# The beginning of a delta-rule attention stage: the first norm beside the weights' loads, no scaled copy of the weights, and the first chunks' preparations on two more banks

### What does this kernel compute?

```
x = x + layernorm(delta(layernorm(x)))            # the stage of the change
x = x + layernorm(ternary_ffn(layernorm(x)))
x = x + layernorm(rope_attention(layernorm(x)))
x = x + layernorm(fp4_ffn(layernorm(x)))

def delta(x):
    q, k, v = (silu(causal_conv4(x @ W.T)) for W in (Wq, Wk, Wv));  q, k = l2norm(q), l2norm(k)   # per head
    beta = sigmoid(x @ Wb.T);  g = -exp(A_log) * softplus(x @ Wa.T + dt_bias)
    def step(S, q_t, k_t, v_t, g_t, b_t):
        S = S * exp(g_t);  u = b_t * (v_t - k_t @ S);  S = S + outer(k_t, u)
        return S, (q_t * dk ** -0.5) @ S
    o = scan(step)
    return (rmsnorm(o) * o_norm_w * silu(x @ Wg.T)) @ Wo.T
```

### Which lines change?

The scaled copy `wf` of the weights is left out: ScalarE scales in the activation that writes `w_hi`, and VectorE in the operation that writes `w_lo`. The weights' loads are issued ahead of the small constants, with `A_log` on a semaphore of its own. The first sequence's norm, root, transposes and cuts move from `begin()` into the first block, between the steps of the split. The second sequence's norm moves on VectorE from behind the coefficients to behind the fifth and the seventh convolution. In `begin()` the turned values and keys of the chunks go to `re_ps` and `qs_ps`, and the differences of a next chunk wait for the exponentials of the chunk before, which read the same banks, not for its scaled values and keys. The first trip's transposes wait for the scaled values of all chunks.

```diff
@@ -367,29 +367,34 @@
         root = s.sb("root", [P, TT * GH], F32)
         nroot = s.sb("nroot", [P, TT * GH], F32)
 
+        B = [s.ps(f"b{k}") for k in range(6)]
+        qs_ps, re_ps = s.ps("qs"), s.ps("recur")
+        ln = LayerNormFront(s, None, ident, half, banks=[re_ps, B[0], B[1], B[2]], x_at=lambda i, t: x_in[:, t, :])
+
         with ExitStack() as prep:
             z = Scope(nc, prep, "dq")
-            stage, wf = z.sb("stage", [P, KC, NW], F32), z.sb("wf", [P, KC, NW], F32)
+            stage = z.sb("stage", [P, KC, NW], F32)
             stage_o, wf_o = z.sb("stage_o", [P, GC, D], F32), z.sb("wf_o", [P, GC, D], F32)
             future_f = z.sb("future", [P, P], F32)
             o_w, a_log = z.sb("o_w", [P, 1], F32), z.sb("a_log", [P, GH], F32)
             w_in = [z.sem(f"w_in{k}") for k in range(KC)]
             wo_in, consts_in, made, cleared = z.sem("wo_in"), z.sem("consts_in"), z.sem("made"), z.sem("cleared")
-            wf_ready, hi_ready, lo_ready, a_ready = z.sem("wf_ready"), z.sem("hi_ready"), z.sem("lo_ready"), z.sem("a_ready")
+            a_in, wf_ready, hi_ready, lo_ready, a_ready = z.sem("a_in"), z.sem("wf_ready"), z.sem("hi_ready"), z.sem("lo_ready"), z.sem("a_ready")
             w_v = a["w_delta"].rearrange("(c p) n -> c p n", p=P)
             small = [(taps[:, :, :], a["taps"]), (mats[:, :, :], a["delta_mats"][0:2].rearrange("n p f -> p n f")),
                      (future_f[:, :], a["delta_mats"][2]), (o_w[:, :], a["o_norm_w"]),
                      (pick[:, :, :, :].rearrange("p j e f -> p (j e f)"), a["delta_pick"]), (cols[:, :], a["delta_cols"]),
-                     (a_log[:, :], a["A_log"].partition_broadcast(P)), (dt_bias[:, :], a["dt_bias"].partition_broadcast(P))]
+                     (dt_bias[:, :], a["dt_bias"].partition_broadcast(P))]
             block = prep.enter_context(nc.Block())
 
             @block.sync
             def _(sp):
                 load_x(sp, 0, x_in, x_loaded)
+                sp.dma_start(a_log[:, :], a["A_log"].partition_broadcast(P)).then_inc(a_in, 16)
+                for k in range(KC):
+                    sp.dma_start(stage[:, k, :], w_v[k]).then_inc(w_in[k], 16)
                 for dst, src in small:
                     sp.dma_start(dst, src).then_inc(consts_in, 16)
-                for k in range(KC):
-                    sp.dma_start(stage[:, k, :], w_v[k]).then_inc(w_in[k], 16)
                 sp.dma_start(stage_o[:, :, :], a["w_o0"].rearrange("(c p) n -> p c n", p=P)).then_inc(wo_in, 16)
 
             @block.gpsimd
@@ -402,32 +407,45 @@
                 pool.wait_ge(made, 3)
                 for e in range(2):
                     pool.memset(head_of[e * GD:(e + 1) * GD, e:e + 1], 1.0).then_inc(made, 1)
+                pool.wait_ge(made, 5)
+                ln.rstd(pool, 0)
+
+            @block.tensor
+            def _(pe):
+                ln.turned.open(pe)
+                ln.transposes(pe, 0)
 
             @block.scalar
             def _(act):
-                act.wait_ge(consts_in, 16 * len(small))
+                ln.hi_cut.open(act)
+                act.wait_ge(a_in, 16)
                 act.activation(neg_a[:, :], a_log[:, :], ACT.Exp).then_inc(a_ready, 1)
                 for k in range(KC):
-                    act.wait_ge(wf_ready, k + 1)
-                    act.activation(w_hi[:, k, :], wf[:, k, :], ACT.Copy).then_inc(hi_ready, 1)
-                act.wait_ge(wf_ready, KC + 1)
+                    act.wait_ge(w_in[k], 16)
+                    act.activation(w_hi[:, k, :], stage[:, k, :], ACT.Copy, scale=WS).then_inc(hi_ready, 1)
+                    if k == 0:
+                        ln.cut_hi(act, 0)
+                act.wait_ge(wf_ready, 1)
                 act.activation(wo_hi[:, :, :], wf_o[:, :, :], ACT.Copy).then_inc(hi_ready, 1)
 
             @block.vector
             def _(dve):
-                for k in range(KC):
-                    dve.wait_ge(w_in[k], 16)
-                    dve.tensor_scalar(wf[:, k, :], stage[:, k, :], WS, None, ALU.mult).then_inc(wf_ready, 1)
-                dve.wait_ge(wo_in, 16)
-                dve.wait_ge(consts_in, 16 * len(small))
-
-                dve.tensor_scalar(wf_o[:, :, :], stage_o[:, :, :], o_w[:, 0:1], WS, ALU.mult, ALU.mult).then_inc(wf_ready, 1)
-                dve.tensor_copy(future[:, :], future_f[:, :]).then_inc(lo_ready, 1)
+                ln.lo_cut.open(dve)
+                dve.wait_ge(x_loaded, 16)
+                ln.normalise(dve, 0)
                 dve.wait_ge(a_ready, 1)
                 dve.tensor_scalar(neg_a[:, :], neg_a[:, :], -1.0, None, ALU.mult).then_inc(lo_ready, 1)
                 for k in range(KC):
                     dve.wait_ge(hi_ready, k + 1)
-                    dve.tensor_tensor(w_lo[:, k, :], wf[:, k, :], w_hi[:, k, :], ALU.subtract).then_inc(lo_ready, 1)
+                    dve.scalar_tensor_tensor(out=w_lo[:, k, :], in0=stage[:, k, :], scalar=WS, in1=w_hi[:, k, :], op0=ALU.mult,
+                                             op1=ALU.subtract).then_inc(lo_ready, 1)
+                    if k == 0:
+                        ln.cut_lo(dve, 0)
+                dve.wait_ge(wo_in, 16)
+                dve.wait_ge(consts_in, 16 * len(small))
+
+                dve.tensor_scalar(wf_o[:, :, :], stage_o[:, :, :], o_w[:, 0:1], WS, ALU.mult, ALU.mult).then_inc(wf_ready, 1)
+                dve.tensor_copy(future[:, :], future_f[:, :]).then_inc(lo_ready, 1)
                 dve.wait_ge(hi_ready, KC + 1)
                 dve.tensor_tensor(wo_lo[:, :, :], wf_o[:, :, :], wo_hi[:, :, :], ALU.subtract).then_inc(lo_ready, 1)
 
@@ -466,9 +484,6 @@
         t1, t2 = decayed[:, 0, :], decayed[:, 1, :]
         U = t1
         S, t3 = s.sb("S", [P, GC, GD], F32), s.sb("t3", [P, GC, GD], F32)
-        B = [s.ps(f"b{k}") for k in range(6)]
-        qs_ps, re_ps = s.ps("qs"), s.ps("recur")
-        ln = LayerNormFront(s, None, ident, half, banks=[re_ps, B[0], B[1], B[2]], x_at=lambda i, t: x_in[:, t, :])
         post = LayerNormPost(s, None, half, tmp=ln.xln, x_at=lambda i, t: x_res[:, t, :])
         SM = GW
         ss_ps = qs_ps[:, SM:SM + 2 * GH * TT].rearrange("p (t h) -> p t h", t=TT)
@@ -618,9 +633,11 @@
                     mm = pe.matmul(gt_ps[e * GD:(e + 1) * GD], ones64[:, :], g[:, :, e:GH:2], start=True, stop=True)
                 mm.then_inc(ev["cum_done"].sem, 1)
 
-            def differences(i, c):
+            def differences(i, c, apart=False):
                 wait(pe, ev["rg_ready"], i, c + 1)
-                if c >= 1:
+                if c >= 1 and apart:
+                    wait(pe, ev["e_ready"], i, 2 * c)
+                elif c >= 1:
                     wait(pe, ev["vn_ready"], i, c)
                     wait(pe, ev["kd_ready"], i, c)
                 for p in range(2):
@@ -645,13 +662,13 @@
             def last_products(i, c, par):
                 products(i, c, par, range(2, NG))
 
-            def turn_values(i, c, par):
+            def turn_values(i, c, par, banks=(B[0], B[1])):
                 wait(pe, ev["e_ready"], i, 2 * c + 2)
                 for k in range(GC):
-                    mm = pe.transpose(B[0][:, toks(k)], v[:, k, toks(c)], ident[:, :])
+                    mm = pe.transpose(banks[0][:, toks(k)], v[:, k, toks(c)], ident[:, :])
                 mm.then_inc(ev["v_turned"].sem, 1)
                 for k in range(GC):
-                    mm = pe.transpose(B[1][:, toks(k)], qk[par][:, GC + k, toks(c)], ident[:, :])
+                    mm = pe.transpose(banks[1][:, toks(k)], qk[par][:, GC + k, toks(c)], ident[:, :])
                 mm.then_inc(ev["k_turned"].sem, 1)
 
             def spread_rows(i):
@@ -762,8 +779,6 @@
                 mm.then_inc(ev["os_done"].sem, 1)
 
             def begin():
-                ln.transposes(pe, 0)
-                ln.wait_parts(pe, 0)
                 for t in range(TT):
                     gates(0, t, 2 + t)
                 for n in range(NPJ):
@@ -776,13 +791,20 @@
                 wait(pe, ev["conv"], 0)
                 wait(pe, ev["qkv_ready"], 0)
                 for c in range(TT):
-                    differences(0, c)
+                    differences(0, c, apart=True)
                     first_products(0, c, 0)
                     last_products(0, c, 0)
-                    turn_values(0, c, 0)
+                    if c == 0:
+                        wait(pe, ev["ex_ready"], 0)
+                    else:
+                        wait(pe, ev["vn_ready"], 0, c)
+                        wait(pe, ev["kd_ready"], 0, c)
+                    turn_values(0, c, 0, (re_ps, qs_ps))
 
             def trip(i, par, first, last, ahead):
                 nxt, prv = at(i, 1), at(i, -1)
+                if first:
+                    wait(pe, ev["vn_ready"], i)
                 for k, free in enumerate((None, "vn_ready", "kd_ready", "at_ready")):
                     if free:
                         wait(pe, ev[free], i)
@@ -889,14 +911,11 @@
```

(49 more changed lines are left out.)

### Where does the old version spend its time?

The page is one execution under the profiler, slowest core; times in us unless marked ns, Lnnn a source line. Parts: engine busy times, 40 slices in busy tenths (PEclk is TensorE's granted clock), DMA queues, the critical chain, the costliest instruction groups (busy, mean ns, idle before and its releaser), DMA issues. The chain is left out here.

```text
span 3636.4 us, 70836 instructions
## 1 busy us (share of the span) xinstructions
PE 3136.3 (86%) x28608; PEld 1789.6 (49%) x28608; DVE 2145.2 (59%) x4148; ACT 1129.8 (31%) x2102; POOL 920.0 (25%) x716
## 2 busy tenths in 40 slices
PE   4799999999998637999988888888888589999998
PEld 2577767677677503444434443444344234444443
DVE  4555755756654367888886666676667472333322
ACT  3134232332341144333333334333443232222221
POOL 0111211311211106777762111111111051111111
PEclk9899899999997558999999899999999899999999
DMA  2000110100000042000000000000000140000000
GB/s 87 13 13 2 37 36 3 36 10 29 25 2 25 24 153 90 0 0 0 0 1 21 1 2 1 2 2 2 1 2 1 36 109 13 12 12 12 12 12 24
DMA packets 40880, 78.24 MB, mean 22 GB/s; under 512 B 4104, under 2 KB 8968, under 8 KB 40584
## 3 DMA queue, kind: packets, MB, share of 16 engines
q1 hardware_dynamic: 40584, 74.06, 6.3%
HBM read 57.27 MB, written 16.78 MB: 20 GB/s over the span
## 5 line engine op out<-in xcount | busy, mean ns | idle before, releaser
L2622 DVE SCALAR_TENSOR_TENSOR fp_h<-fp_up,fp_silu 128x512 f32<-128x512 f32 x88 | 60.8, 691 | 395.2 <-PE fp_up L2511 199.6
L2129 ACT ACTIVATE ra_prob<-ra_t 128x512 f32<-128x512 f32 (+3 forms) x512 | 196.7, 438 | 167.1 <-PE ra_t L2008 163.5
L2239 DVE TENSOR_REDUCE ra_mx<-ra_s 128x1 f32<-128x128 f32 x448 | 194.1, 474 | 85.0 <-PE ra_s L1983 81.0
L2580 POOL TENSOR_TENSOR fp_h_lo<-fp_h,fp_h_hi 128x512 f16<-128x512 f32 x88 | 108.3, 1231 | 516.5 <-ACT fp_h_hi L2557 516.5
L1190 DVE SCALAR_TENSOR_TENSOR da_acc<-da_b,da_taps,da_acc 128x511 f32<-128x511 f32 (+2 forms) x216 | 160.3, 744 | 117.7 <-ACT da_acc L909 112.0
L1629 PE MATMUL tf_y<-tf_w,tf_h_hi 128*128 128x512 bf16 x512 | 195.3, 381 | 32.7 <-DVE tf_h_lo L1752 32.5
L1650 PE MATMUL tf_z<-io_xT_hi,tf_w 128*128 128x512 f16 x512 | 195.6, 382 | 9.9 <-PEq L1487 9.9
L1705 POOL TENSOR_TENSOR tf_sq<-tf_h 128x512 f32<-128x512 f32 x120 | 178.6, 1488 | 85.8 <-DVE tf_h L1747 84.6
L1651 PE MATMUL tf_z<-io_xT_lo,tf_w 128*128 128x512 f16 x512 | 195.4, 382 | 0.0
L1630 PE MATMUL tf_y<-tf_w,tf_h_lo 128*128 128x512 bf16 x512 | 194.7, 380 | 0.0
L2509 PE MATMUL fp_gate<-io_xT_hi,fp_w_hi 128*128 128x512 f16 x352 | 135.3, 384 | 45.1 <-POOL fp_w_lo L2433 24.0
(11 more groups left out here) (379 smaller groups left out, 8184.8 us busy)
## 6 DMA issues: line engine op xcount, KB each, us to landing
fp_words<-fp_words SPq DMA_DIRECT2D x33, 256.0 KB
da_x_in<-x SPq DMA_DIRECT2D x8, 1024.0 KB, 5.5
da_x_res<-x SPq DMA_DIRECT2D x8, 1024.0 KB, 5.5
mixed<-da_x_res SPq DMA_DIRECT2D x8, 1024.0 KB, 4.3
io_x<-mixed SPq DMA_DIRECT2D x8, 1024.0 KB, 13.4
out<-io_x SPq DMA_DIRECT2D x8, 1024.0 KB, 4.3
fp_scl<-fp_scales SPq DMA_DIRECT2D x33, 128.0 KB
tq_stage<-W_fc_T SPq DMA_DIRECT2D x16, 256.0 KB, 5.1
```

Of the source, the lines that this page charges most:

```text
L2129: act.activation(wedge(j, e, k), t_ps[step(j, k, e) % RING][:, k * P:T], ACT.Exp, scale=SCORE_SCALE).then_inc(ev["exp_done"].sem, 1)
L2239: dve.reduce_max(mx[:, j % 2, t, e:e + 1], banks[e][:, 0:(t + 1) * P], AX).then_inc(ev["mx_ready"].sem, 1)
```

### How fast was the old version?

| | |
|---|---|
| median of three runs | 3637.9 us |
| profiled execution, its time | 3638.45 us |
| its span in the trace | 3636.4 us |
| TensorE busy, mean granted clock | 3136.3 us (86%), 0.92 |
| VectorE / ScalarE / GpSimd busy | 2145.2 / 1129.8 / 920.0 us |
| TensorE busy in 0:20, 20:40, 40:60, 60:80 us | 0.00, 0.67, 18.59, 20.00 us |
| TensorE busy in 80:100, 100:120, 120:140, 140:160 us | 3.65, 12.04, 13.83, 19.88 us |

### What happened to the run time?

Change in run time: -1.1%.

The changed kernel takes 3602.7 us (median of four runs, 3593.86 to 3609.11) against 3639.36 us (four runs, 3635.45 to 3652.6) of the kernel before. The ratio is 0.9887, 95% interval 0.9861 to 0.9913, so it is faster by 32 to 51 us. The profiled executions differ by 41.3 us in their spans.

A forecast was written before the change was run, and what follows sets the result against it. The prediction took chains of waits, not an engine, to bound the kernel where the change acts. Its terms, 11.5 + 8 + 10.5 - 0.5 = 29.5 us saved, gave 3608 us, range 3594 to 3622.

The forecast's parts named there:

- The first norm beside the loads: Kernel start: the norm runs while VectorE waits for weights; first projection near 31 us, not 44.42, so 13.5 us saved.
- A slow start of TensorE: At the first projection: TensorE starts after a pause at its slow rate; 2 us taken off the saving.
- The second norm inside the convolutions: Between g and the first differences: differences about 9 us earlier, less 1 us charged for the norm on VectorE; 8 us.
- Two more banks for the chunks: Chunk preparations: next differences run beside VectorE's work, about 5.5 us a chunk; three chunks took 27 us; 10.5 us saved.
- The longer wait of the first trip's transposes: Ahead of the first trip: its first transposes wait longer; 0.5 us lost.
- The sum reaches the end: Whole kernel: all 29.5 us saved lie ahead of a serial chain, so they should reach the end, at 3608 us.
- The way to the other side: Long TensorE-bound stages: granted clock falls from 0.92 to 0.905, costing about 51 us, ending at 3659; slower given 0.02.

### Why the prediction came out right, and which of its steps missed

The main cause of the measured outcome is that three waits, all in the serial beginning of the delta stage, were taken off one chain: the first trip's row spread, with which the trip's own solving begins on TensorE, starts 33.4 us earlier (105.40 us against 138.80), and what follows, the same instructions in both kernels, takes as long as before within its scatter. The prediction had 29.5 us for it and 3608 us in all; the kernel takes 3602.7, 36.7 us less than before. The interval of the ratio, 32 to 51 us, holds the 33.4 and not the 29.5: the mechanism was right, and several terms of the sum were too small, one too large. Along the chain the lead is 14.3 us at the gates, 13.6 at the log decay g, 22.7 at the first differences, 35.3 at the fourth chunk's blocks and 33.4 at the row spread.

**The first norm beside the loads: right in size, the reasons incomplete.** The prediction said that the gates would start 13.5 us earlier, near 31 us, because the norm no longer begins behind the last split of the weights. They started 14.30 us earlier, at 30.12. It put this down to the norm's place, with the splits ending near 30 us as before. But the splits end there only because the norm's work now stands among them. With the norm put back behind the loads alone, the gates started at 38.95 us, so its place is worth 8.83; with the scaled copy put back as well, at 42.50, so the copy is worth 3.55; the rest, 1.92 us, is what the loads' order and VectorE's order in the first block leave, and no run tells these two apart. The three don't add up one by one: with the norm beside the loads, putting the copy back costs only 1.53 us (one execution), since VectorE has waits to fill.

The copy's work went into operations that take no longer for it: VectorE's split of one weight tile takes 1.77 us with the scaling inside and took 1.76 us without, while the copy alone took 0.97 us for the same 1548 columns. The Trainium skill, page "VectorE: DVE Perf Modes", section "Mode 2×_2P — use both read ports for one tensor", says that an f32 operation with one tensor can run at twice the rate of one with two; the 0.97 and 1.76 us, 1.8 times as long, come near to that.

**A slow start of TensorE: mis-sized.** The prediction took 2 us off, because TensorE would come to the gates after a pause. It did: after 11.7 us of idleness its first twelve gate matmuls started 0.33 us apart, the others 0.17. But in the kernel before nine of them were as slow, although transposes ran right ahead; from the first gate matmul to the first projection it takes 9.98 us now and took 9.57, so the change lost 0.4 us. For this stretch of both kernels the column of the granted clock reads 1.00, so there the level is taken from the distance of the matmuls; with only the banks put back, sixteen gate matmuls were as slow, and the column reads 0.50 for them (29.6 to 34.6 us). The Trainium skill, page "TensorE: Matmul & The Clock Gate", section "What's actually happening", says that the slow level, 1.2 GHz, is the engine's state at rest and that activity lifts it. From the figures of the same page of the Trainium skill, section "Wait — 56ns, not 53.3ns?" an estimate for matmuls of 396 columns is 330 ns from start to start at the slow level and 168 ns at the fast one, 2.4 GHz, as the rows have it.

**The second norm inside the convolutions: right, its charge too high.** The prediction gave 9 us for the first differences less 1 us for the convolutions. The differences gained 9.15 us on g. With only this norm put back behind the coefficients the row spread started 8.26 us later, since GpSimd, which works in order, held the key norms (4.16 us) and the rows behind the norm's root; the norm's charge on the convolutions was 0.3 us, from the first projection to their end 31.63 us against 31.31 without it. It was cheap because TensorE set their pace and VectorE had gaps of 1.1 us in most of them.

**Two more banks for the chunks: mechanism right, mis-sized.** The prediction expected 5.5 us a chunk and 10.5 us saved. A chunk takes 5.01 us, and three of them 12.1 us less than before (15.0 against 27.1). With only the banks put back they took 24.6 us and the wait of 3.6 us for the scaled keys stood ahead of each. Of the 12.1 us 8.0 are the wait itself, 7.66 us a chunk against 5.01 with all matmuls at the fast level; 4.1 are TensorE's clock, which the prediction didn't name in this term. In the kernel before, two of the three chunks behind the first had matmuls at the slow level (9.29 and 10.15 us; the granted clock is 0.72 from 118 to 124 us and 0.58 from 127 to 134), with only the banks put back one had (9.29 us), and in the changed kernel none has: its granted clock is 1.00 from 83 to 99 us. In all five kernels with the two more banks (the changed one and four with another part put back) every such chunk took 5.0 us; in the two without them three of six were slow. So in these seven executions the slow chunks go with the waits, and how many turn slow differs.

**The longer wait of the first trip's transposes: mis-sized.** The prediction took off 0.5 us. From the last scaled keys to the row spread it takes 3.49 us now (101.91 to 105.40) and took 1.62: 1.9 us. All sixteen transposes stand behind the scaled values, where four had run ahead, and twelve of them took 2.76 us at the slow level instead of 1.56.

**The sum reaches the end: right, and the rest is scatter.** The parts put back, 10.45 us for first norm and copy, 8.26 for the second norm and 8.33 for the banks, make 29.0 us with the rest of 1.92; with 2.5 us of slow chunks and 1.5 us of nine slow gate matmuls, which the run with the banks back and the run with norm and copy back didn't have, this is 33.0 of 33.4 us. From the row spread to the end it takes 3497.6 us in the kernel before and 3489.7 in the changed one; the five kernels with a part put back, which have the same instructions there, take 3485.1 to 3503.4. So the 7.9 us that the profiled execution gained behind the row spread lie within the scatter. On the way the lead wanders, from 29.0 us at the first stored sequence to 41.3 at the end. Trips of the same instructions differ. Two windows from one stored sequence to the next, the first of the kernel before, the second of the changed one (length, busy time of PE, PEld, DVE, ACT and POOL with the number of their instructions, granted clock, DMA share, GB/s):

```profile
520.23:670.41 150.18, 139.34 (x1928) 105.55 (x1928) 87.89 (x200) 46.87 (x83) 28.08 (x19) 0.90 0.07 23
```

```profile
491.27:634.30 143.03, 133.33 (x1928) 101.00 (x1928) 87.54 (x200) 46.62 (x83) 28.30 (x19) 0.94 0.07 25
```

The same 1928 matmuls, in windows that differ by 7 us, at a granted clock of 0.90 and 0.94. With the banks put back, such a trip (148.3 us at 0.87) came two trips later, and its predecessor took 141.9. So this part of the difference goes with the execution; whether the change brings a few us more or less than 33.4 in the mean isn't settled by these runs. The way to the other side that the prediction named, a granted clock of 0.905 in the long stages behind, didn't come: behind the row spread the granted clock is 0.92 in both kernels, over the whole 0.922 and 0.920.

### What carries over to other kernels?

The beginning of a pipelined stage has no trip ahead of it to hide in, so a wait on its chain counts in full; read it as one chain from load to first trip and ask at each engine what it could do while it waits. An engine that works in order, here GpSimd, can hold up urgent work behind work that isn't: move the input of the less urgent one earlier, where its engine has gaps. And parts of a change that fill the same waits aren't to be priced one by one: the scaled copy cost 1.5 us beside the norm and 3.6 without it.

### What did the runs show of the hardware that was not expected?

How long TensorE stays slow is not told by the work right ahead alone. Two kernels with the norm behind the loads ran every gate matmul at the fast level, 0.17 us apart, after sixteen transposes and a wait of 1.4 to 1.5 us; the kernel before ran the first nine 0.33 us apart after the same transposes and a wait of 1.4 us. Behind a pause of 11.7 to 13.6 us the slow ones were 10, 10, 12 and 16 in four kernels.

GpSimd's power takes 1.03 us for 4 columns and 4.16 us for 24: it grows with the number of columns even at this size, and it was the longest single operation between the convolutions and the first differences.
